# Softmax denominators in four 32-column tiles, with reciprocals spread by transfers

## The edit

The denominators leave step PV for a step of their own, DS, that is taken for four key tiles at a time, after the value sums of every second batch. Each head's 512 queries are cut in two halves; each half goes to a tile of 32 columns of its own, so that `pv_d` holds four blocks of 32 rows and 256 columns. The logarithm and the reciprocal run on 256 columns, into `r_h` (two buffers). Eight transfers from SBUF to SBUF, issued by SyncE, copy each block to both 32-row halves of its head's rows in `r_sb`. The multiply (NM) stands one batch later, `o_sb` has two buffers, and the buffers of `p_sb` come free by DS. The bias of the output projection is loaded into the place of the bias of V once that has been used.

```diff
+    def sums(j):
+        g, p, b = batches[j]
+        for ki in (2 * b, 2 * b + 1):
+            steps.append(("PV", first[batches[j]] + ki % 2, g, p, ki))
+        if b % 2 == 1:
+            for ki in range(2 * b - 2, 2 * b + 2):
+                steps.append(("DS", first[batches[j]] + ki - 2 * b, g, p, ki))
+        if b == 2 * g + 1:
+            steps.append(("NE", NP * g + p, g, p))
...
         if j > 0:
             g0, p0, b0 = batches[j - 1]
-            for ki in (2 * b0, 2 * b0 + 1):
-                steps.append(("PV", first[batches[j - 1]] + ki % 2, g0, p0, ki))
-            if b0 == 2 * g0 + 1:
-                steps.append(("NE", NP * g0 + p0, g0, p0))
-        if j > 1:
-            g0, p0, b0 = batches[j - 2]
-            if b0 == 2 * g0 + 1:
-                steps.append(("NM", NP * g0 + p0, g0, p0))
+            if j > 2 and batches[j - 3][2] == 2 * batches[j - 3][0] + 1:
+                g1, p1, _ = batches[j - 3]
+                steps.append(("NM", NP * g1 + p1, g1, p1))
+            sums(j - 1)
+    sums(len(batches) - 1)
...
+                elif s[0] == "NE":          # SyncE
+                    m = s[1]
+                    sy.wait_ge(s_rd, m + 1)
+                    if m > 0:
+                        sy.wait_ge(s_ao, m)
+                    for row in range(0, 128, 32):
+                        for q in range(2):
+                            e.dma_start(out=r_sb[row:row + 32, 256 * q:256 * q + 256],
+                                        in_=r_h[row // 64 * 64 + 32 * q:row // 64 * 64 + 32 * q + 32, m % 2, :]).then_inc(d_rb, DMA16)
...
-                    for hd in range(2):         # TensorE, in PV
-                        i = e.matmul(pv_d[64 * hd:64 * hd + 64, off:512], ones[:],
-                                     p_sb[:, n % P_BUFS, hd, off:512], start=(ki == 0), stop=(ki == 4 * g + 3),
-                                     tile_position=(0, 64 * hd), skip_group_check=True)
+                elif s[0] == "DS":
...
+                    for hd in range(2):
+                        for q in range(2):
+                            lo = max(off - 256 * q, 0)
+                            if lo < 256:
+                                row = 64 * hd + 32 * q
+                                i = e.matmul(pv_d[row:row + 32, lo:256], ones[:, 0:32], p_sb[:, n % P_BUFS, hd, 256 * q + lo:256 * q + 256],
+                                             start=(ki == 0), stop=(ki == 4 * g + 3), tile_position=(0, row), skip_group_check=True)
+                    i.then_inc(s_ds, 1)
...
                     dv.wait_ge(s_oe, m + 1)     # VectorE, NM
-                    dv.wait_ge(s_rd, m + 1)
-                    e.tensor_tensor(qa[:, p, g * 512:(g + 1) * 512], o_sb[:], r_sb[:], ALU.mult).then_inc(s_ao, 1)
+                    dv.wait_ge(d_rb, 8 * DMA16 * (m + 1))
+                    e.tensor_tensor(qa[:, p, g * 512:(g + 1) * 512], o_sb[:, m % 2, :], r_sb[:], ALU.mult).then_inc(s_ao, 1)
...
-                    ac.wait_ge(s_pv, last_step[m] + 1)
-                    if m > 0:
-                        ac.wait_ge(s_ao, m)
-                    e.activation(r_sb[:], pv_d[:], AF.Ln, bias=0.0, scale=1.0).then_inc(s_ld, 1)
+                    ac.wait_ge(s_ds, last_step[m] + 1)
+                    if m > 1:
+                        ac.wait_ge(d_rb, 8 * DMA16 * (m - 1))
+                    e.activation(r_h[:, m % 2, :], pv_d[:, 0:256], AF.Ln, bias=0.0, scale=1.0).then_inc(s_ld, 1)
                     ac.wait_ge(s_ld, m + 1)
-                    e.activation(r_sb[:], r_sb[:], AF.Exp, bias=0.0, scale=-1.0).then_inc(s_rd, 1)
+                    e.activation(r_h[:, m % 2, :], r_h[:, m % 2, :], AF.Exp, bias=0.0, scale=-1.0).then_inc(s_rd, 1)
```

More of the change, by code:

```diff
@@ L287, in schedule @@
             g0, p0, b0 = batches[j - 1]
-            for ki in (2 * b0, 2 * b0 + 1):
-                steps.append(("PV", first[batches[j - 1]] + ki % 2, g0, p0, ki))
-            if b0 == 2 * g0 + 1:
-                steps.append(("NE", NP * g0 + p0, g0, p0))
-        if j > 1:
-            g0, p0, b0 = batches[j - 2]
-            if b0 == 2 * g0 + 1:
-                steps.append(("NM", NP * g0 + p0, g0, p0))
+            if j > 2 and batches[j - 3][2] == 2 * batches[j - 3][0] + 1:
[3 more added lines that the diff above has]
+    sums(len(batches) - 1)
     g, p, b = batches[-1]
-    for ki in (2 * b, 2 * b + 1):
-        steps.append(("PV", first[batches[-1]] + ki % 2, g, p, ki))
-    steps.append(("NE", NP * g + p, g, p))
     steps.append(("NM", NP * g + p, g, p))
@@ L377, in build_nc @@
         bfn_bc = E(nc.sbuf_tensor("bfn_bc", [128, D], F32))
-        bpj_bc = E(nc.sbuf_tensor("bpj_bc", [128, D], F32))
-        o_sb = E(nc.sbuf_tensor("o_sb", [128, 512], F32))
+        o_sb = E(nc.sbuf_tensor("o_sb", [128, 2, 512], F32))
         r_sb = E(nc.sbuf_tensor("r_sb", [128, 512], F32))
+        r_h = E(nc.sbuf_tensor("r_h", [128, 2, 256], F32))
         tri01 = E(nc.sbuf_tensor("tri01_sb", [128, 128], BF16))
@@ L398, in build_nc @@
         fb = E(nc.psum_tensor("fb", [128, 2, 512], F32))
+        bpj_bc = bv_bc
         w_st = wq
@@ L423, in build_nc @@
         d_bp = E(nc.semaphore("d_bp"))
+        d_rb = E(nc.semaphore("d_rb"))
         d_vc = E(nc.semaphore("d_vc"))
@@ L431, in build_nc @@
         s_pv = E(nc.semaphore("s_pv"))
+        s_ds = E(nc.semaphore("s_ds"))
         s_const = E(nc.semaphore("s_const"))
@@ L535, in sync_program @@
                     e.dma_start(out=bfn_bc[:], in_=bffn_d.rearrange("(a b) -> a b", a=1).broadcast_to((128, D))).then_inc(d_bf, DMA16)
+                    sy.wait_ge(s_ue, evacuated("V", G - 1, 3, 1))
                     e.dma_start(out=bpj_bc[:], in_=bproj_d.rearrange("(a b) -> a b", a=1).broadcast_to((128, D))).then_inc(d_bp, DMA16)
+                elif s[0] == "NE":
[7 more added lines that the diff above has]
+                                        in_=r_h[row // 64 * 64 + 32 * q:row // 64 * 64 + 32 * q + 32, m % 2, :]).then_inc(d_rb, DMA16)
                 elif s[0] == "OUT":
@@ L681, in tensor_program @@
                     pe.wait_ge(s_ue, evacuated("V", ki // 4, ki % 4, p // 4))
+                    if ki == 0 and m > 0:
+                        pe.wait_ge(s_oe, m)
+                    for hd in range(2):
+                        i = e.matmul(pv_o[64 * hd:64 * hd + 64, off:512], v_sb[:, ki, (2 * p + hd) * 64:(2 * p + hd + 1) * 64],
+                                     p_sb[:, n % P_BUFS, hd, off:512], start=(ki == 0), stop=(ki == 4 * g + 3),
+                                     tile_position=(0, 64 * hd), skip_group_check=True)
+                    i.then_inc(s_pv, 1)
+                elif s[0] == "DS":
+                    _, n, g, p, ki = s
+                    off = 128 * max(0, ki - 4 * g)
+                    m = NP * g + p
                     if ki == 0:
@@ L684, in tensor_program @@
                         if m > 0:
-                            pe.wait_ge(s_oe, m)
                             pe.wait_ge(s_ld, m)
                     for hd in range(2):
-                        e.matmul(pv_o[64 * hd:64 * hd + 64, off:512], v_sb[:, ki, (2 * p + hd) * 64:(2 * p + hd + 1) * 64],
-                                 p_sb[:, n % P_BUFS, hd, off:512], start=(ki == 0), stop=(ki == 4 * g + 3),
-                                 tile_position=(0, 64 * hd), skip_group_check=True)
-                    for hd in range(2):
-                        i = e.matmul(pv_d[64 * hd:64 * hd + 64, off:512], ones[:],
-                                     p_sb[:, n % P_BUFS, hd, off:512], start=(ki == 0), stop=(ki == 4 * g + 3),
-                                     tile_position=(0, 64 * hd), skip_group_check=True)
-                    i.then_inc(s_pv, 1)
+                        for q in range(2):
[5 more added lines that the diff above has]
+                    i.then_inc(s_ds, 1)
         def vector_program(e):
@@ L737, in vector_program @@
                     dv.wait_ge(s_pv, last_step[m] + 1)
-                    if m > 0:
-                        dv.wait_ge(s_ao, m)
-                    e.tensor_copy(o_sb[:], pv_o[:]).then_inc(s_oe, 1)
+                    if m > 1:
+                        dv.wait_ge(s_ao, m - 1)
+                    e.tensor_copy(o_sb[:, m % 2, :], pv_o[:]).then_inc(s_oe, 1)
                 elif s[0] == "NM":
@@ L826, in scalar_program @@
                     if n >= P_BUFS:
-                        ac.wait_ge(s_pv, n - P_BUFS + 1)
+                        ac.wait_ge(s_ds, n - P_BUFS + 1)
                     e.activation(p_sb[:, n % P_BUFS, :, off:512], sc[:, n % 2, :, off:512], AF.Exp, bias=0.0, scale=0.125).then_inc(s_exp, 1)
```

## What the kernel has to compute

```python
qkv = layernorm(x) @ Wqkv + bqkv          # q, k, v: 16 heads of 64
attn = einsum('bhqd,bhkd->bhqk', q, k) * 64 ** -0.5
attn = softmax(where(causal, attn, -inf))
x = x + einsum('bhqk,bhkd->bhqd', attn, v) @ Wproj + bproj
h = layernorm(x)
x = x + h @ W.T + b + (h @ V_r) @ C.T
```

## Where the time went without the edit

| what | before |
|---|---|
| time, median of 3 runs | 586.48 us |
| time of the profiled execution | 586.77 us |
| its span, slowest core | 585.2 us |
| TensorE (PE) busy | 531.9 us, 91% |
| ScalarE (ACT) busy | 345.0 us, 59% |
| VectorE (DVE) busy | 248.9 us, 43% |
| GpSimd (POOL) busy | 177.6 us, 30% |
| chain that ended last | PE 73%, ACT 7%, issue 6%, DMA 6%, DVE 5% |
| value sums, line 688 | 640 products, 111.5 us busy |
| denominators, line 692 | 640 products, 109.4 us busy |
| granted TensorE clock, all slices | 0.9 or more of full speed |

### Its profile

How to read it: one execution, slowest core, us unless ns; L and a number is a source line. 1 busy time by engine, 2 the same in 40 slices (tenths; PEclk the granted TensorE clock), 3 DMA queues, 4 the chain that set the end, 5 groups by cost and what they waited for, 6 DMA issues and landing times.

```text
span 585.2 us, 12565 instructions; the slowest of 8 cores (581.6 to 585.2 us)
## 1 busy us (share of the span) xinstructions
PE 531.9 (91%) x4545; PEld 245.2 (42%) x4545; DVE 248.9 (43%) x413; ACT 345.0 (59%) x473; POOL 177.6 (30%) x207
## 2 busy tenths in 40 slices
PE   0578999899899999999999999999999999999986
PEld 0334344444444444444444434444444444444443
DVE  2164344545443542433223245544345343444562
ACT  2524265666666766566676667666676665765151
POOL 4000144421222111100112125554535444333351
PEclk9999999999999999999999999999999999999999
DMA  8999700111105100100004566112222221120103
GB/s 184 182 213 175 125 1 2 39 38 37 36 6 106 37 26 12 37 1 2 2 2 58 88 123 94 55 55 73 73 73 73 73 73 53 57 74 37 72 1 144
DMA packets 18220, 38.25 MB, mean 65 GB/s; under 512 B 3417, under 2 KB 9585, under 8 KB 18161
## 3 DMA queue, kind: packets, MB, share of 16 engines
q1 hardware_dynamic: 7745, 26.84, 14.5%
q0 software_dynamic: 10416, 10.62, 13.4%
HBM read 39.68 MB, written 8.39 MB: 82 GB/s over the span
## 4 chain that ended last, share of the span: by engine, by line
PE 73%; ACT 7%; issue 6%; DMA 6%; DVE 5%; POOL 1%; ACTq 0%; DVEq 0%; SPq 0%; POOLq 0%
PE fb L592 35%; PE sc L670 12%; PE pv_o L688 8%; PE pv_d L692 8%; PE sc L595 4%; ACT p_sb L828 4%; DMA wv<-wqkv 4%; PE fb L595 2%; ACT xn_b L811 1%; DMA k_fm<-x 1%; DVE stats L717 1%; DMA x_in<-x 1%; DVE stats L718 1%; PE fb L641 1%; PE fb L639 1%
## 5 line engine op out<-in xcount | busy, mean ns | idle before, releaser
L828 ACT ACTIVATE p_sb<-sc 128x1024 bf16<-128x1024 f32 (+1 forms) x320 | 268.1, 891 | 130.0 <-PE sc L670 129.6
L563 POOL TENSOR_TENSOR p_sb<-p_sb,tri_sb 128x256 bf16<-128x256 bf16 x128 | 86.7, 689 | 305.1 <-ACT p_sb L828 304.2
L688 PE MATMUL pv_o<-p_sb,v_sb 128*64 128x512 bf16 (+3 forms) x640 | 111.5, 349 | 2.7 <-POOL p_sb L563 1.6
L692 PE MATMUL pv_d<-p_sb,ones 128*64 128x512 bf16 (+3 forms) x640 | 109.4, 347 | 0.0
L670 PE MATMUL sc<-qa,k_fm 64*128 64x512 bf16 (+3 forms) x640 | 91.8, 349 | 14.7 <-ACT p_sb L828 11.8
L592 PE MATMUL fb<-wv,xnt 128*64 128x512 bf16 x608 | 76.1, 383 | 1.3 <-DVE wq L789 0.9
L581 POOL TENSOR_TENSOR wq<-wq,bfn_bc 128x512 f32<-128x512 f32 x32 | 40.6, 1289 | 75.9 <-DVE xn_b L734 58.0
L592 PE MATMUL fb<-xnt,wk 128*64 128x512 bf16 x496 | 61.8, 383 | 0.9 <-DVE qa L767 0.9
L592 PE MATMUL fb<-xnt,wq 128*64 128x512 bf16 x496 | 60.9, 382 | 0.0
L670 PEld LDWEIGHTS sc<-qa,k_fm 64*128 64x128 bf16 x640 | 24.8, 93 | 77.2 <-issue 71.3
L688 PEld LDWEIGHTS pv_o<-p_sb,v_sb 128*64 128x64 bf16 x640 | 36.9, 110 | 34.5 <-issue 6.1
(11 more groups left out here) (78 smaller groups left out, 436.9 us busy)
## 6 DMA issues: line engine op xcount, KB each, us to landing
x_in<-x SPq DMA_DIRECT2D x22, 512.0 KB, 4.1
y<-wq SPq DMA_DIRECT2D x16, 512.0 KB, 2.7
xnt<-x SPq DMA_DIRECT2D x6, 512.0 KB, 3.7
k_fm<-x SPq DMA_DIRECT2D x4, 512.0 KB, 9.2
wq<-wqkv POOLq DMA_DIRECT2D x2, 1024.0 KB, 37.4
wk<-wqkv POOLq DMA_DIRECT2D x2, 1024.0 KB, 44.3
wq<-wffn POOLq DMA_DIRECT2D x1, 2048.0 KB, 17.5
wk<-wproj POOLq DMA_DIRECT2D x1, 2048.0 KB, 18.7
```

The source lines that it names most:

```text
L563: e.tensor_tensor(part, part, tri01[:].unsqueeze(1).broadcast_to((128, 2, 128)), ALU.mult).then_inc(s_mask, 1)
L688: e.matmul(pv_o[64 * hd:64 * hd + 64, off:512], v_sb[:, ki, (2 * p + hd) * 64:(2 * p + hd + 1) * 64], p_sb[:, n % P_BUFS, hd, off:512], st ...
L692: i = e.matmul(pv_d[64 * hd:64 * hd + 64, off:512], ones[:], p_sb[:, n % P_BUFS, hd, off:512], start=(ki == 0), stop=(ki == 4 * g + 3), ti ...
L828: e.activation(p_sb[:, n % P_BUFS, :, off:512], sc[:, n % 2, :, off:512], AF.Exp, bias=0.0, scale=0.125).then_inc(s_exp, 1)
```

## A guess before measuring

The prediction took TensorE to bound the attention stage (busy 98.36 of 100 us in its middle). From 586.5 us it took 25 and added 8, 3 and 2, giving 574.5, say 575 us, range 566 to 591.

## Measured

New time over old: 1.0535, so slower.

The changed kernel takes 619.31 us (median of 4 runs) beside 587.54 us for the kernel before (median of 4). One run of each was in a slower state of the chip (623.06 and 624.76 us), so the ratio is that of the other three: 1.0535, with a 95% interval of 1.0476 to 1.0593. The changed kernel is slower by 5%.

The account below looks back on a forecast made before the run.

Parts of the forecast that it names:

- 25 us taken from TensorE: Denominator products in the attention stage: four tiles side by side halve a full key tile's streaming, 58 us down to 33.
- 13 us given back: Costs that come back: 8 us for changes of tile shape, 3 us more waiting, 2 us at the end.
- elsewhere the multiply stands a batch later, so the transfers should be hidden: Transfers of reciprocals before the multiply, except at the end: claimed hidden, with no cost in the sum.
- the forecast had 2: End of the kernel: last normalisation waits for transfers, partly under the last FFN products; 2 us.
- 8 for changes of shape: TensorE in attention: each of 80 denominator groups adds one change of tile shape at 0.1 us; 8 us.
- 3 for waits: Attention batches without denominators leave the exponentials less cover: about 3 us more waiting.
- The way to the other side: Denominator tiles don't stream side by side, or loads pace them at 0.2 us: 25 us vanish, 13 stay, about 599 us.
- the slower side: Whole kernel: the outcome of being slower by over 2%, given a chance of 0.08.

## Review

### Why the prediction was wrong

The forecast was 575 us, with 25 us taken from TensorE and 13 us given back; the kernel takes 619.3 us.

**The main cause.** The spread of the reciprocals is a chain of eight transfers issued one after another by SyncE. The eighth issue starts 4.3 us after the first (0.575 us each in the median, and 0.04 us between them) and its transfer lands 1.9 us later, so a set takes 6.1 us at least; VectorE, which works in order, stands before the multiply for 72.7 us in all. With the transfers left out the kernel took 580.2 us, beside 588.1 for the kernel before; with all transfers kept and the multiply moved one batch later (with a second buffer for the reciprocals and bf16 sums of values) 586.5 us; with four transfers instead of eight 585.9 us, beside 587.0 for the kernel before. With the transfers kept and the old 64-column tiles put back it stayed at 624.9 us. So the wait for the transfers is the cause, and the tiles are not.

**The step that failed** is the sentence that elsewhere the multiply stands a batch later, so the transfers should be hidden. It priced a transfer by its landing, 2.2 us in a row for one 32 KB load, and had no term for eight issues in series. Nor did it set the delay against the shortest stretch that must cover it. The table gives, on the slowest core of each, the time from group to group, by the start of VectorE's copy of a group's last pair (us):

| stretch | before | changed | without transfers |
|---|---|---|---|
| first copy to end of group 0 | 41.4 | 55.7 | 43.2 |
| group 1 | 98.3 | 97.8 | 96.8 |
| group 2 | 138.4 | 143.2 | 133.8 |
| group 3 | 191.9 | 197.5 | 186.9 |
| last copy to the end | 40.4 | 47.7 | 42.6 |

In group 0 a pair has two batches. There the loop of issues, landing and multiply, which must go round before the next pair's transfers may start, takes 8.0 us on average and replaces the pair's own pace of 6.2 us (without transfers): 12.5 us are lost in 8 pairs. In group 1 pairs are longer than the loop and nearly all is hidden, as forecast (1.0 us lost). In groups 2 and 3 (9.4 and 10.6 us lost) the waits and the low clock behind them come together, and what each cost is not told apart. Two pairs meet the two 2 MB weight loads, and their last transfers land after 6.2 and 4.9 instead of 1.9 us; VectorE waits 7.3 and 4.4 us for them. That the loads cause this is read from the times and not tested by itself, but in all four runs with transfers, where the first of these loads was issued at times from 310.9 to 335.2 us, landings of over 5 us began 6 to 7 us behind its issue. At the end nothing is left to hide behind: 5.1 us more than without transfers, where the forecast had 2.

**What the forecast had no term for: the clock.** A pause of TensorE cost more than itself. After one such wait it was busy for 2.39 of 5 us, and then its granted clock was 0.50 (its level of 1.2 GHz) from 360 to 379 us though it was busy throughout; the value sums of two key tiles took 0.89 instead of 0.53 us to the next group. Over the run the slowest core had a mean clock of 0.964. Of the 37.1 us between this core and the slowest one without transfers, 20.1 us are idle and 17.0 us are the same products taking longer. In each of the three runs in which VectorE waited little for the reciprocals (at most 21.8 us) the mean clock of every core of the profiled execution was 0.989 or more.

**The tiles: right in mechanism, with a smaller net gain.** Four tiles do stream side by side: a key tile of denominators fell from 0.21 to 0.11 us, and a change of tile shape cost the 0.1 us that the trace of the kernel before had shown. The Trainium skill, "TensorEngine Tiling (Array Packing)", section "Key Properties", says that a change of tiling mode drains TensorE; the 0.1 us at each change agrees. The net gain of that part was forecast at 14 us (25 of streaming less 8 for changes of shape and 3 for waits) and measured at 7.9 us, the run without transfers. Some 2 us of the shortfall go with the clock: that run's cores at 0.999 took 572.8 and 573.0 us, and the cores of the kernel before at 0.999 or 1.000 took 581.6 to 585.2, 583.0 on average, so like cores differ by 10 us. Another 2 us are group 0, which is slower even without transfers (43.2 against 41.4 us). That is read from the cores and the table, not tested.

**The way to the other side** that was named, tiles that don't stream side by side, would have given 599 us. The time did end on the slower side, which had a chance of 0.08, but by the term that had been called hidden.

### What to carry to other kernels

Price a set of small transfers by the issues in series on one queue ahead of the last one, plus the last one's time from issue to landing (here 4.3 and 1.9 us), and hold that sum against the shortest stretch that has to cover it, not the average one; where the loop closes over a single buffer, the sum becomes the pace. An engine that works in order passes such a wait on to all that stands behind it in its order, so put the consumer far enough behind, with a second buffer, or make the set smaller; here either one brought the time back to that of the kernel before. A saving on TensorE is kept only while TensorE stays fed: here the same products took 17.0 us longer, beside 20.1 us more of pauses.

### What the runs showed of the hardware

The issue of a small transfer was not cheaper here. A 32 KB copy of 32 rows of 1 KB within SBUF held SyncE's queue for 0.575 us (median; 0.507 to 1.817), while in the kernel before the issue of a 512 KB store of 128 rows from SBUF to HBM took 0.343 us (median of 16). The two differ in rows and in direction as well as in size, and no run tells which of these sets the time. The Trainium skill, "DMA: Bandwidth & Descriptors", section "Issuing engines are not separate DMA queues", says that the time to initiate a DMA is usually small relative to the DMA itself; here it is 0.575 of the 1.9 us from issue to landing for one, and in a set of eight the issues ahead of the last (4.3 us) are the longer part, so the measurement decides.

A granted clock of 0.50 (the 1.2 GHz level) held from about 360 to 379 us in the changed kernel with TensorE busy for every us of it, after a pause of 2.6 us within 5 us, and came back to 1.00 only behind that. With four transfers instead of eight, after 2.46 busy us of 5, it was 0.50 from 360 to 365 us and 0.86 in the 5 us behind that, again with TensorE busy throughout.
